# Four score banks in turn: two transposed score pairs in even steps, two plain ones in odd steps

## The edit

In an even step TensorE computes the transposed pairs of this step and of the next one, into the first and the second pair of banks; in an odd step it computes the two plain pairs that the two steps together owe, into the same two pairs of banks. So a transposed pair now waits for the maximum that last read its banks, and a plain pair for the exponential that last read them. ScalarE takes both exponentials in the even step, VectorE both maxima in the odd one, each ahead of the other work of that step. The work itself is the same.

```diff
-            def scores(b, g, i, banks=(S,)):
+            def scores(b, g, i, lead=False):
...
-                wait(pe, max_ready, n + 1 - len(banks))
+                wait(pe, max_ready, n - 1)
+                if not lead:
+                    pe.wait_ge(exp_ready, n - LEAD + 1)
                 for a in range(2):
                     r = 64 * a
-                    last = pe.matmul(banks[i % len(banks)][:, a, :],
+                    last = pe.matmul(k.score_pair[i % 2][:, a, :],
...
-                wait(pe, exp_ready, n)
+                wait(pe, exp_ready, n - 1)
+                pe.wait_ge(max_ready, min(n // 2 * 2 + LEAD + i % 2 - 1, NB * STEPS))
                 for a in range(2):
                     r = 64 * a
-                    last = pe.matmul(ST[:, a, :],
+                    last = pe.matmul(k.score_pair[i % 2][:, a, :],
...
                 for step in range(STEPS):
                     g, i = divmod(step, 8)
-                    if attend:
+                    if attend and i % 2 == 0:
                         scores_t(b, g, i)
-                        if entry or step + LEAD < STEPS:
-                            scores(*ahead(b, step))
+                        scores_t(b, g, i + 1)
+                    if attend and i % 2 and (entry or step + LEAD < STEPS):
+                        scores(*ahead(b, step - 1))
+                        scores(*ahead(b, step))
...
-                    if attend:
+                    if attend and i % 2 == 0:
                         exp(b, g, i)
+                        exp(b, g, i + 1)
...
-                    if attend and (entry or step + LEAD < STEPS):
+                    if attend and i % 2 and (entry or step + LEAD < STEPS):
+                        find_max(*ahead(b, step - 1))
                         find_max(*ahead(b, step))
```

More of the change, by code:

```diff
@@ L1093, in transformer @@
     scratch = k.qk_scratch
-    S, ST = k.score_pair
     PV, T, M = bank[4], bank[5], bank[6:8]
@@ L1450, in _ @@
             for n in range(LEAD):
-                scores(0, n // 8, n % 8, (S, ST))
+                scores(0, n // 8, n % 8, True)
                 if n == 9:
@@ L1522, in exp @@
                     wait(act, pv_mm, b * 16 + g * 4 + t - 1)
-                act.activation(probs[:, t % 2, 2 * jj:2 * jj + 2, :], ST[:, :, :], ACT.Exp,
+                act.activation(probs[:, t % 2, 2 * jj:2 * jj + 2, :],
+                               k.score_pair[i % 2][:, :, :], ACT.Exp,
                                scale=DH ** -0.5).then_inc(exp_ready, 1)
@@ L1646, in move_v, with find_max @@
                 dve.tensor_copy(v[:, :, :], v_next[:, :, :]).then_inc(v_ready, 1)
-            def find_max(b, g, i, banks=(S,)):
+            def find_max(b, g, i):
                 jj, t = divmod(i, 4)
@@ L1653, in find_max @@
                 out = maxes[:, g % 2, :].rearrange("p (a o) -> p a o", a=2)
-                dve.tensor_reduce(out[:, :, 4 * jj + t], banks[i % len(banks)][:, :, :],
+                dve.tensor_reduce(out[:, :, 4 * jj + t], k.score_pair[i % 2][:, :, :],
                                   axis=AX.X, op=ALU.max).then_inc(max_ready, 1)
@@ L1770, in _ @@
             for n in range(LEAD):
-                find_max(0, n // 8, n % 8, (S, ST))
+                find_max(0, n // 8, n % 8)
                 if n == 9:
```

## The program it belongs to

```python
def _attention(x, W_q, W_k, W_v, W_o):
    ...
    scale = sqrt(N_HEADS / dm)
    ...
    attn = jax.nn.softmax(scale * jnp.einsum('bnqd,bnkd->bnqk', q, k), axis=-1)
    o = jnp.einsum('bnqk,bnkd->bnqd', attn, v)
    o = o.transpose(0, 2, 1, 3).reshape(b, l, dm)
    return o @ W_o.T
...
x = x + a_alpha * _attention(_ada_rmsnorm(x, t, attn_gamma_w, attn_beta_w), W_q, W_k, W_v, W_o)
f_alpha = (t @ ffn_alpha_w.T)[:, None, :]
return x + f_alpha * _swiglu(_ada_rmsnorm(x, t, ffn_gamma_w, ffn_beta_w), gate_w, hidden_w, out_w, out_b)
```

## Baseline

| | before |
|---|---|
| median of 3 runs | 1191.36 us (1189.87 to 1191.98) |
| profiled execution: time, span | 1189.2 us, 1187.4 us |
| TensorE (PE) busy | 1089.0 us, 92% |
| VectorE (DVE) busy | 719.0 us, 61% |
| ScalarE (ACT) busy | 638.5 us, 54% |
| chain that ended last, transposed score pairs (L1320) | 9% |
| chain that ended last, plain score pairs (L1301) | 5% |
| VectorE maxima (L1654) | 256 of 1225 ns |
| ScalarE exponentials (L1523) | 256 of 1023 ns |
| granted TensorE clock, mean | 0.949 |

### Its profile

One profiled execution on the slowest core, in us unless ns is written; L12 is line 12 of the kernel. 1 busy time (PEld: TensorE's weight loads), 2 busy tenths in 40 slices (PEclk: granted clock), 3 DMA queues, 4 the chain that ended last, 5 costly groups with the idle time before them and its releaser, 6 DMA issues.

```text
span 1187.4 us, 18646 instructions
## 1 busy us (share of the span) xinstructions
PE 1089.0 (92%) x6950; PEld 736.2 (62%) x6950; DVE 719.0 (61%) x1076; ACT 638.5 (54%) x994; POOL 364.0 (31%) x299
## 2 busy tenths in 40 slices
PE   5648899999994798999999999999999999999978
PEld 2116688888873242566666666666666656646768
DVE  1364666666675767666666675666665666665242
ACT  0124677777773356655555564664665565555431
POOL 0014345666551000322321421331241232223233
PEclk9758999999997599999999999999999999999989
DMA  9971111111103232122131131132122122200000
GB/s 333 412 199 36 54 55 54 54 36 38 36 1 125 63 111 68 72 55 59 50 90 37 36 126 37 37 104 58 28 86 69 44 81 55 62 12 2 9 10 18
DMA packets 48937, 86.37 MB, mean 73 GB/s; under 512 B 9040, under 2 KB 21200, under 8 KB 46608
## 3 DMA queue, kind: packets, MB, share of 16 engines
q1 hardware_dynamic: 44400, 80.99, 20.8%
q10 hardware_dynamic: 4448, 4.20, 1.4%
HBM read 61.82 MB, written 23.07 MB: 71 GB/s over the span
## 4 chain that ended last, share of the span: by engine, by line
PE 60%; DVE 3%; ACT 2%; issue 2%; POOL 1%; SPq 0%; DMA 0%; POOLq 0%; ACTq 0%; DVEq 0%
PE bank L75 12%; PE bank L1332 11%; PE bank L76 10%; PE bank L77 10%; PE score_pair L1320 9%; PE score_pair L1301 5%; DVE maxes L1654 1%; PE bank L1340 1%; PE bank L1258 1%; ACT probs L1523 1%; PE bank L1369 1%; PE bank L1349 1%; DVE act_t_lo L1685 1%; PE bank L1309 1%; ACT act_t_hi L1541 0%
## 5 line engine op out<-in xcount | busy, mean ns | idle before, releaser
L1654 DVE TENSOR_REDUCE maxes<-score_pair 128x2 f32<-128x1024 f32 x256 | 312.8, 1225 | 218.3 <-PE score_pair L1301 217.3
L1523 ACT ACTIVATE probs<-score_pair 128x1024 f32<-128x1024 f32 x256 | 261.9, 1023 | 222.4 <-PE score_pair L1320 222.2
L1806 POOL TENSOR_TENSOR hid_lo<-full_c,hid_hi 128x512 fp32r<-128x512 f32 x64 | 83.2, 1301 | 267.2 <-ACT hid_hi L1553 267.2
L75 PE MATMUL bank<-act_t_hi,wt_hi 128*128 128x256 f32 (+1 forms) x520 | 160.8, 309 | 1.3 <-DVE act_t_hi L1631 1.3
L76 PE MATMUL bank<-act_t_lo,wt_hi 128*128 128x256 f32 (+1 forms) x520 | 149.0, 287 | 0.0
L77 PE MATMUL bank<-act_t_hi,wt_lo 128*128 128x256 f32 (+1 forms) x520 | 148.7, 286 | 0.0
L1320 PE MATMUL score_pair<-stack_q,stack_k 49*128 49x512 f32 x512 | 129.9, 504 | 13.6 <-ACT probs L1523 11.4
L1332 PE MATMUL bank<-probs,v 128*32 128x512 f32 x1024 | 139.9, 619 | 0.1
L75 PEld LDWEIGHTS bank<-act_t_hi,wt_hi 128*128 128x128 f32 x520 | 100.0, 192 | 60.1 <-issue 57.2
L1301 PE MATMUL score_pair<-stack_k,stack_q 48*128 48x512 f32 x512 | 111.7, 432 | 8.0 <-DVE maxes L1654 4.0
L75 PE MATMUL score_pair<-up_hi,h_hi 128*128 128x512 f32 x256 | 106.8, 417 | 2.2 <-POOL h_lo L939 2.2
(11 more groups left out here) (176 smaller groups left out, 1984.7 us busy)
## 6 DMA issues: line engine op xcount, KB each, us to landing
qk_scratch<-split SPq DMA_DIRECT2D x28, 512.0 KB, 2.7
stack_q<-qk_scratch SPq DMA_DIRECT2D x192, 64.0 KB, 2.1
stack_k<-qk_scratch SPq DMA_DIRECT2D x192, 64.0 KB, 2.1
stage<-wdd_t SPq DMA_DIRECT2D x8, 1024.0 KB, 9.1
stage<-wdu_t SPq DMA_DIRECT2D x8, 1024.0 KB, 11.4
xt<-x_t SPq DMA_DIRECT2D x8, 512.0 KB, 3.7
xres<-x SPq DMA_DIRECT2D x8, 512.0 KB, 4.7
xt<-pieces SPq DMA_DIRECT2D x8, 512.0 KB, 3.3
```

Source lines behind the costliest of these rows:

```text
L75: pe.matmul(out, left[0], right[0], start=start, stop=False)
L1523: act.activation(probs[:, t % 2, 2 * jj:2 * jj + 2, :], ST[:, :, :], ACT.Exp, scale=DH ** -0.5).then_inc(exp_ready, 1)
L1654: dve.tensor_reduce(out[:, :, 4 * jj + t], banks[i % len(banks)][:, :, :], axis=AX.X, op=ALU.max).then_inc(max_ready, 1)
L1806: pool.tensor_tensor(out, value, hi, ALU.subtract)\
```

## A guess before measuring

The prediction took TensorE as the bound: 0.3 us lost in 12 of 16 step pairs of seven sequences (25 us), plus perhaps 2 us in the light first sequence, gave 1217 us, 8 times in 10 between 1193 and 1242.

## Timing with the edit

Run time went up by 5.2%.

The changed kernel takes 1253.13 us (median of 4 runs, 1250.05 to 1253.24) against 1190.61 us, a ratio of 1.0519 with a 95% interval of 1.0498 to 1.0541: 62 us slower. The forecast was 1217 us, between 1193 and 1242.

The account below looks back on a forecast made before the run.

Parts of the forecast that it names:

- TensorE is the bound and the change gives it no less to do: Where the change acts: TensorE busy 79.60 of 80 us at full clock; the change removes no work from it.
- The second transposed pair waits for the second maximum behind a short odd step: Odd step without product with V: second maximum ends at 2.91 us, pair due at 2.63, TensorE stands about 0.3 us.
- 0.3 us in 12 of 16 step pairs: Over seven sequences: 84 waits of 0.3 us, 25 us in all, nearly all on the path that sets the end.
- some tenths: Even side: second exponential fits (2.58 against 3.62 us) unless ScalarE first has tanh and split, about 1.2 us; then tenths lost.
- The light first sequence adds perhaps 2 us: First sequence: claimed to add perhaps 2 us to the 25 us of the other seven.
- the grouping: Bursts of two pairs of one kind: both maxima must be done within one odd step; before, each reader had a whole step.
- The strongest way to the other side: Stall hidden by longer odd steps, same-kind pairs closer than 0.33 us: 0.05 us off 256 bursts, about 1179 us; faster: chance 0.17.

## Afterwards

### Why the prediction found the wait and missed its size and the clock

**The main cause** of the 62 us is that both maxima of two steps are now asked for in one odd step, and take VectorE 2.36 us in a row, while TensorE needs the banks back for the next transposed pairs. With maxima over half of the keys (1.29 us for the two), and nothing else altered, the changed kernel took 1175.8 us, 77 us less, and was 3.7 us under the kernel before with the same shorter maxima (1179.4 us). In the first of the eight sequences, which has no MLP of a neighbour beside it to fill TensorE's time, the clock fell to half as well; that is at least 11.5 of the 25.4 us lost there. The forecast of 27 us in all fell short in two terms: 23 us in that first sequence, 13 in the others.

**TensorE is the bound and the change gives it no less to do: right.** In the sequences with an MLP beside them it stayed busy for 77.82 of 80 us, with 538 matmuls instead of 556 done in that time.

**The second transposed pair waits for the second maximum behind a short odd step: right, but each wait was undersized.** The forecast had the second maximum done 2.91 us after the odd burst of two plain pairs began, the second transposed pair due at 2.63, and so 0.3 us lost. The end of the maxima was right: they begin 0.54 us behind the burst, not 0.45, but take 2.36 us, not 2.46, and end at 2.90. Left out was what follows. Another 0.15 us passes from that end to the matmul, which starts at 3.05, and the product with V then follows 0.43 us behind the pair instead of 0.33. The even step grew from 3.29 to 3.80 us, 0.51.

**"0.3 us in 12 of 16 step pairs": the term was mis-sized.** It gave 3.6 us per sequence, where 5.5 were measured. Step by step against the kernel before, the second transposed pair was late in 13 of 16 even steps of one sequence: by about 0.5 us each in six of them (8, 14, 16, 28, 30 and the next 0; 3.1 together), by 0.14 to 0.40 in seven more (1.7 together). So the count was nearly right and the mean cost 0.37 us. The other 0.8 us are in odd steps (17, 19 and 21), which the forecast named only in passing ("some tenths") and did not sum: there the second plain pair waits for a late exponential. The timeline of the changed kernel at step 17 (L1660 maxima, L1552 tanh, L1527 exponentials, L1302 plain pairs):

```profile
742.72 1.22 DVE L1660 TENSOR_REDUCE maxes<-score_pair 128x2 f32<-128x1024 f32 x1
...
743.85 0.68 DVE L1726 SCALAR_TENSOR_TENSOR full_c<-bank,xn_c 128x512 f32<-128x512 f32 x1
...
744.63 0.60 ACT L1552 ACTIVATE xn_c<-bank 128x512 f32<-128x512 f32 x1 [4.85 <-DVE full_c L1726]
...
745.64 1.93 ACT L1527 ACTIVATE probs<-score_pair 128x1024 f32<-128x1024 f32 x2
...
747.12 1.09 PE L1302 MATMUL score_pair<-stack_k,stack_q 48*128 48x512 f32 x4
...
747.68 0.21 PEld L1302 LDWEIGHTS score_pair<-stack_k,stack_q 48*128 48x128 f32 x2 [0.38 <-issue]
```

The MLP's product on VectorE (L1726) comes behind the second maximum, ScalarE's tanh (L1552) behind that product, the two exponentials behind the tanh, and the second plain pair, loaded at 747.68, behind the second exponential, which ended at 747.57. Summed over the seven sequences behind the first, the forecast was 25 us and the measurement 38.5 (8.1 + 27.3 + 3.1; the first of them still began at the low clock, which cost it 1.4). With the shorter maxima these losses vanished as well, so they have the same root.

**"The light first sequence adds perhaps 2 us": this is the step that failed.** It lost 25.4 us. From step 13 on TensorE has little between its bursts of scores there (light steps), so waits are not absorbed: two light steps went from 3.66 to 4.59 us at full clock. The kernel before showed the danger: in its light steps plain pairs already waited for a maximum (0.21 us at 439.86). And the clock was left out of the sum altogether. After 440 us, with TensorE waiting 0.97 and 0.63 us in two steps, the granted clock fell to 0.50 (1.2 GHz), the matmuls of a transposed pair took 0.79 instead of 0.50 us, and two steps 5.93 us. With 52 useless matmuls put into those waits the clock was 1.00 from 450 to 490 us, two steps took 4.47 us, and the kernel took 1238.5 us, 14.6 us less for more work. The Trainium skill, TensorE: Matmul & The Clock Gate, "What's actually happening", has the array throttled by default and released by activity; this run agrees. Of the other 14 us of the first sequence about 7 are waits by an estimate: nine pairs of light steps, each 4.47 us even with the fill, against 3.66 before. For the rest, ahead of those pairs, the traces show a clock of 0.50 in 410 to 420 us (0.94 before), but no run parts it from the waits. TensorE idled in light steps before the change too, at full clock; how much idling tips the clock was not measured.

**Is it the shared banks or the grouping?** The forecast blamed the grouping. With the banks shared in the same way, but one transposed and one plain pair in each burst as before, a sequence with an MLP kept its 94.8 us, so beside an MLP the grouping is the whole cost. In the first sequence sharing alone cost 13.7 us (84.40 against 70.74), since a burst there must wait for the other kind's reader; a clock of 0.66 in 440 to 470 us is part of it. That kernel took 1201.9 us, a ratio of 1.0113 to the one before.

**The strongest way to the other side was real, but small.** It held that two pairs of one kind could follow each other faster. Once the maxima were short, four of the five middle sequences took 94.7 us with bursts of one kind and 94.8 to 94.9 without (the fifth took 95.4): 0.1 us, not the 1.6 us per sequence that 0.05 us a burst would be. The stall was not hidden, as that passage also held it might be.

### What to carry to other kernels

When two results that one engine must read are put into one burst, ask when the second buffer comes free: the delay to the first read, plus both reads, against the shortest step that lies between, not the mean one. Bursts of two kinds whose readers are different engines let both read at once; bursts of one kind leave one reader idle and the other with a double load. And price a phase in which the matmul engine has no other work between the bursts separately: waits there are paid in full (3.66 to 4.59 us for two steps), and the granted clock may fall on top (to 5.93 us).

### What the runs showed that was not expected

- Adding 52 matmuls that nobody reads made the kernel 14.6 us faster (1253.1 to 1238.5), by a clock of 0.83 to 1.00 instead of 0.50 in 450 to 500 us. At half clock the busy share even looks better: 8.35 of 10 us with 31 matmuls, against 8.12 with 50 at full clock.
- Splitting a burst in two, with the second transposed pair behind the product with V, costs 0.19 us (even step 3.48 against 3.29 us) even when nothing waits: 3.0 us per sequence, as much as six waits of 0.5 us.
- Halving the maxima also made the kernel before 11.5 us faster (1190.9 to 1179.4), although they seemed off its path: beside an MLP nothing changed (94.8 us), but the light first sequence went from 70.74 to 65.58 us, and 3.9 us more came ahead of it (copy of V at 397.42 instead of 401.32).
